# Reordered beginnings of the three cross attentions in an eight-stage decoder kernel

## What was changed

Tokens are loaded ahead of the first weights and context; constants needed only later move behind the first masks under a semaphore of their own. In layer 0 the order on PE becomes transposes, queries, gates, then keys, and the vector engine makes the first context's rest instead of GpSimd. The rounding of layer 2's weights and the row indices for layer 1, done by the vector engine at the start, move into the last batch of layer 0's attention, and the transposes of those weights into the mixture after it. In layers 2 and 3 some of the keys and values of the first batch are placed between the steps of the query projection. The scalar engine copies all six value groups of each attention's first batch, which the vector engine did. Banks are renumbered to suit. The arithmetic is the same.

```diff
         ATT = {0: 0, 2: 1, 3: 2}
-        QBANK = {0: (6, 7), 2: (6, 7), 3: (6, 3)}
+        QBANK = {0: (0, 1), 2: (1, 2), 3: (6, 3)}
+        FIRST_KEYS = {0: (4, 5, 6, 7, 0, 1), 2: (0, 1, 2, 3, 4, 5), 3: (0, 1, 2, 7, 0, 1)}
+        FIRST_VALUES = {0: (4, 6, 7, 4, 6, 7), 2: (0, 6, 7, 4, 6, 7), 3: (4, 6, 7, 4, 6, 7)}
+        START_IN, LATER_IN = 16 * 9, 16 * 10
         TURN = (4, 6, 7)
...
             split_weights(1, w0[:, 2])
-            context_rest(0, 0)
             queries(0, 0)
...
                 support_rest(0)
+                queries(3, 0)
                 context_rest(3, 1)
-                queries(3, 0)
                 support_rest(1)
...
-            sp.dma_start(w0[:, 1:3, :, :], A["w0"][:, 1:3]).then_inc(sem("wkv_in"), 16)
-            sp.dma_start(ctxT, A["ctxT"][0]).then_inc(sem("ctx_in"), 16)
+            sp.dma_start(ident2[:, 0:128], A["ident"]).then_inc(sem("const_in"), 16)
             sp.wait_ge(sem("x_cleared"), 1)
...
                 sp.dma_start(x[QP * (b % 2):QP * (b % 2) + NQ, b // 2, :], A["x"][b]).then_inc(sem("x_in"), 16)
-            for dst, name in ((ident2[:, 0:128], "ident"), (spread[:, :], "spread"), (headmask[:, :, :], "headmask"), (cols[:, :], "cols"),
-                              (w2n[:, :, :], "w2n"), (gw[:, :, :, :], "gw")):
-                sp.dma_start(dst, A[name]).then_inc(sem("const_in"), 16)
+            sp.dma_start(w0[:, 1:3, :, :], A["w0"][:, 1:3]).then_inc(sem("wkv_in"), 16)
+            sp.dma_start(ctxT, A["ctxT"][0]).then_inc(sem("ctx_in"), 16)
+            sp.dma_start(cols[:, :], A["cols"]).then_inc(sem("const_in"), 16)
+            sp.dma_start(headmask[:, :, :], A["headmask"]).then_inc(sem("const_in"), 16)
+            for m in (0, 4):
+                sp.dma_start(w0[:, m, :, :], A["w0"][:, m]).then_inc(sem("const_in"), 16)
+            sp.dma_start(spread[:, :], A["spread"]).then_inc(sem("const_in"), 16)
             sp.dma_start(ident2[:, 128:192], A["turned_ident"][:, 64:128]).then_inc(sem("const_in"), 16)
             sp.dma_start(ident2[:, 192:256], A["ident"][:, 64:128]).then_inc(sem("const_in"), 16)
-            for m in (0, 3, 4):
-                sp.dma_start(w0[:, m, :, :], A["w0"][:, m]).then_inc(sem("const_in"), 16)
             sp.dma_start(tg[:, :], A["gates"].partition_broadcast(128)).then_inc(sem("const_in"), 16)
-            sp.dma_start(seg, A["seg"].partition_broadcast(128)).then_inc(sem("const_in"), 16)
-            sp.dma_start(seg8[0:NB, 0, :], A["seg"].rearrange("(b q) -> b q", q=NQ)).then_inc(sem("const_in"), 16)
-            sp.dma_start(gseg[0:GR, :], A["gseg"]).then_inc(sem("const_in"), 16)
-            sp.dma_start(gidx[0:GR, 1:3, :], A["gconst"]).then_inc(sem("const_in"), 16)
-            for r in range(3):
-                sp.dma_start(rows[:, r, :], A["rows"][r].partition_broadcast(128)).then_inc(sem("const_in"), 16)
+
+            def later_loads():
+
+                sp.dma_start(w0[:, 3, :, :], A["w0"][:, 3]).then_inc(sem("later_in"), 16)
+                sp.dma_start(gw[:, :, :, :], A["gw"]).then_inc(sem("later_in"), 16)
+                sp.dma_start(w2T[:, :, :], A["w2n"]).then_inc(sem("later_in"), 16)
+                sp.dma_start(seg, A["seg"].partition_broadcast(128)).then_inc(sem("later_in"), 16)
+                sp.dma_start(seg8[0:NB, 0, :], A["seg"].rearrange("(b q) -> b q", q=NQ)).then_inc(sem("later_in"), 16)
+                sp.dma_start(gseg[0:GR, :], A["gseg"]).then_inc(sem("later_in"), 16)
+                sp.dma_start(gidx[0:GR, 1:3, :], A["gconst"]).then_inc(sem("later_in"), 16)
+                for r in range(3):
+                    sp.dma_start(rows[:, r, :], A["rows"][r].partition_broadcast(128)).then_inc(sem("later_in"), 16)
             def attention_loads(l):
                 def load_mask(i, bi):
...
                 load_mask(0, 0)
+                if l == 0:
+                    load_mask(0, 1)
+                    later_loads()
                 load_context(l, 1)
-                load_mask(0, 1)
+                if l:
+                    load_mask(0, 1)
                 for i in range(1, NB // 2):
...
+                def first_values(j):
+
+                    if j == 0 and l == 2:
+                        pe.wait_ge(sem("k_hi"), 6 * 8 * a + 1)
+                        pe.wait_ge(sem("k_lo"), 6 * 8 * a + 1)
+                    if j >= 3:
+                        pe.wait_ge(sem("v_ready"), 6 * 8 * a + (j - 2 if l != 2 or j > 3 else 1))
+                    value_group(0, j, FIRST_VALUES[l][j])
+
                 if part == "first":
...
                     for g in range(6):
+                        if l == 0 and g == 4:
+                            pe.wait_ge(sem("q_sb"), 1)
                         if l == 3:
...
                         else:
-                            key_group(0, g, g)
+                            key_group(0, g, FIRST_KEYS[l][g])
                     return
                 if part == "support keys":
-                    for g, bank in enumerate((0, 1, 2, 7, 0, 1)):
-                        if g < 4:
-                            pe.wait_ge(sem("sup_hi"), 6)
-                            pe.wait_ge(sem("sup_mid"), 6)
-                        else:
+                    for g in groups:
+                        if g >= 4:
                             pe.wait_ge(sem("k_hi"), 6 * 16 + g - 3)
                             pe.wait_ge(sem("k_lo"), 6 * 16 + g - 3)
-                        key_group(0, g, bank)
+                        key_group(0, g, FIRST_KEYS[l][g])
+                    return
+                if part == "first values":
+                    for j in groups:
+                        first_values(j)
                     return
...
                     pe.wait_ge(sem("gate_ready"), 2)
-                for c in range(NCH):
-                    for j in (2 * c, 2 * c + 1):
-                        if j >= 3:
-                            pe.wait_ge(sem("v_ready"), 6 * 8 * a + j - 2)
-                        value_group(0, j, TURN[j % 3])
-                        if j % 2 == 0:
-                            score_round(0, 0, c)
+                    score_round(0, 0, 0)
+                    first_values(0)
+                    first_values(1)
+                    score_round(0, 0, 1)
+                    first_values(2)
+                    first_values(3)
+                    score_round(0, 0, 2)
+                    first_values(4)
+                    first_values(5)
+                if l == 2:
+                    first_values(3)
+                    score_round(0, 0, 0)
+                    first_values(4)
+                    score_round(0, 0, 1)
+                    first_values(5)
+                    score_round(0, 0, 2)
+                if l == 3:
+                    first_values(0)
+                    score_round(0, 0, 0)
+                    first_values(1)
+                    first_values(2)
+                    score_round(0, 0, 1)
+                    first_values(3)
+                    first_values(4)
+                    score_round(0, 0, 2)
+                    first_values(5)
                 if l == 3:
...
                         up(c)
+                    if l == 0 and c == 0:
+                        turn_weights2()
                     for r in (0, 1) if c == 1 else (c,) if 2 <= c < N else ():
                         if r == first:
+                            if l == 0:
+                                pe.wait_ge(sem("w2T_sb"), 1)
                             probabilities_to_rows()
...
                 a = ATT[l]
+                if l == 2:
+                    attention(l, "first values", (0,))
+                if l == 3:
+                    attention(l, "support keys", (0,))
                 wait_T()
...
                     last.then_inc(sem("refT_psum"), 1)
+                    attention(l, "support keys", (1,))
                     pe.wait_ge(sem("refT_sb"), 2)
-                    attention(l, "support keys")
+                    pe.wait_ge(sem("sup_hi"), 6)
+                    pe.wait_ge(sem("sup_mid"), 6)
                     src = oT
...
                     last.then_inc(sem("ref_psum"), 1)
-                    pe.wait_ge(sem("ref_sb"), 1)
+                if l == 2:
+                    pe.wait_ge(sem("k_hi"), 6 * 8 * a + 3)
+                    pe.wait_ge(sem("k_lo"), 6 * 8 * a + 3)
                 wq = w0[:, 0] if l == 0 else w3[:, 1] if l == 3 else w2T[:, 0:2]
...
                 if l == 0:
-                    turn_weights2()
-                pe.wait_ge(sem("q_sb"), a + 1)
-                if l == 0:
                     for t in range(TT):
                         for k in range(KT):
-                            last = nc.tensor.matmul(P[5 + t // 2][:, D * (t % 2):D * (t % 2) + D],
+                            last = nc.tensor.matmul(P[2 + t // 2][:, D * (t % 2):D * (t % 2) + D],
                                                     hT[:, k, 128 * t:128 * t + 128], w0[:, 4, k, :],
...
```

(179 more changed lines are left out.)

13 lines of the change are left out of this document (removed).

## The computation

```python
x = x + tanh(g_xattn[0]) * L0_xattn(layernorm(x), ctx, mask, ...)   # q = rmsnorm(x) @ wq.T; k, v = ctx @ wk.T, ctx @ wv.T
x = x + tanh(g_ffn[0])   * L0_ffn(layernorm(x), ...)                # out = sigmoid(rmsnorm(x) @ wg.T) * (attention @ wo.T)
x = x + tanh(g_xattn[1]) * L1_xattn(layernorm(x), ctx, seg, ...)    # a window of 9 keys around a looked-up row
x = x + tanh(g_ffn[1])   * L1_ffn(layernorm(x), ...)
x = x + tanh(g_xattn[2]) * L2_xattn(layernorm(x), ctx, mask2, ...)  # q and output with 8-bit rounded tokens and weights
x = x + tanh(g_ffn[2])   * L2_ffn(layernorm(x), ...)
x = x + tanh(g_xattn[3]) * L3_xattn(layernorm(x), ctx, ...)         # sup = relu(ctx @ W_fc.T + b); ref = relu(x @ W_fc.T + b)
x = x + tanh(g_ffn[3])   * L3_ffn(layernorm(x), ...)                # q from ref, k and v from sup; result = ref + attention
# every attention: 16 heads of 16 columns, softmax(q k^T / 4 [+ mask]) v
```

## Baseline

| what | value |
|---|---|
| median of three runs | 1693.8 us (1693.49 to 1694.01) |
| profiled execution, its own time | 1692.18 us |
| its span in the profile | 1690.4 us |
| PE busy (matmul) | 1556.6 us, 92% |
| DVE busy | 1118.2 us, 66% |
| ACT busy | 945.3 us, 56% |
| POOL busy | 501.1 us, 30% |
| mean granted TensorE clock | 0.962 |

### One profiled run, no edit

One profiled execution on the slowest core, in us unless ns is written; L12 is line 12 of the kernel. 1 busy time (PEld: TensorE's weight loads), 2 busy tenths in 40 slices (PEclk: granted clock), 3 DMA queues, 4 the chain that ended last, 5 costly groups with the idle time before them and its releaser, 6 DMA issues. The chain is left out here.

```text
span 1690.4 us, 36433 instructions
## 1 busy us (share of the span) xinstructions
PE 1556.6 (92%) x14186; PEld 1291.0 (76%) x14186; DVE 1118.2 (66%) x2637; ACT 945.3 (56%) x1580; POOL 501.1 (30%) x498
## 2 busy tenths in 40 slices
PE   4899999998999888997999999989799999999977
PEld 3688888887985567885878888768578888888865
DVE  6777777766557544556776766766466667666755
ACT  3566666654544443543656656655355566755653
POOL 2222222205548501552222212105442323331012
PEclk9999999998999998998999999998999999999988
DMA  4111111005720203330110111031100111100020
GB/s 159 38 47 43 43 43 43 2 2 161 196 58 19 71 23 124 85 97 32 61 54 22 58 46 54 2 107 31 56 30 27 38 38 38 38 2 2 2 69 27
DMA packets 40481, 88.00 MB, mean 52 GB/s; under 512 B 7720, under 2 KB 28248, under 8 KB 37112
## 3 DMA queue, kind: packets, MB, share of 16 engines
q1 hardware_dynamic: 38120, 78.96, 14.7%
q0 software_dynamic: 2192, 6.72, 1.4%
HBM read 85.20 MB, written 0.46 MB: 51 GB/s over the span
## 5 line engine op out<-in xcount | busy, mean ns | idle before, releaser
L273 POOL TENSOR_TENSOR C<-area,C 128x750 fp32r<-128x750 f32 x96 | 173.1, 1822 | 364.8 <-ACT C L1228 364.8
L1284 ACT ACTIVATE area<-P 125x448 f32<-125x448 f32 x384 | 203.6, 541 | 97.1 <-PE P L737 95.6
L627 PE MATMUL P<-C,ws 128*128 128x500 f32 x864 | 220.7, 405 | 13.2 <-POOL C L273 12.7
L627 PEld LDWEIGHTS P<-C,ws 128*128 128x128 f32 x864 | 161.7, 194 | 49.9 <-issue 20.2
L1829 DVE COPY area<-P 125x448 f32<-125x448 f32 x192 | 119.5, 622 | 95.7 <-PE P L737 95.0
L627 PE MATMUL P<-ws,C 128*125 128x256 f32 x1152 | 145.6, 284 | 3.0 <-DVE flags L1652 1.8
L627 PEld LDWEIGHTS P<-ws,C 128*125 128x125 f32 x1152 | 138.2, 186 | 11.5 <-issue 7.5
L716 PE MATMUL P<-K,Qm 32*112 32x500 f32 x1728 | 138.5, 417 | 7.5 <-DVE v L1778 4.1
L755 PE MATMUL P<-area,v 125*32 125x112 f32 x4608 | 141.5, 263 | 0.7 <-ACT hT L1295 0.7
L755 PEld LDWEIGHTS P<-area,v 125*32 125x32 f32 x4608 | 106.0, 110 | 41.8 <-issue 17.5
L627 PE MATMUL P<-hs,wus_a 128*128 128x448 f32 x444 | 120.5, 393 | 3.1 <-POOL wus_b L321 2.6
(11 more groups left out here) (305 smaller groups left out, 3104.4 us busy)
## 6 DMA issues: line engine op xcount, KB each, us to landing
area<-in_ctxT SPq DMA_DIRECT2D x24, 1500.0 KB, 6.6
wu<-in_up SPq DMA_DIRECT2D x37, 256.0 KB, 2.9
wu<-in_up SPq DMA_DIRECT2D x36, 192.0 KB, 3.1
maskf<-in_mask SPq DMA_DIRECT2D x16, 328.1 KB
wd<-in_down SPq DMA_DIRECT2D x37, 128.0 KB, 2.1
win<-in_wo SPq DMA_DIRECT2D x4, 512.0 KB, 4.3
wd<-in_down SPq DMA_DIRECT2D x18, 96.0 KB, 2.3
maskraw<-in_mask SPq DMA_DIRECT2D x8, 187.5 KB
```

The lines of the kernel that those rows point to most:

```text
L273: nc.gpsimd.tensor_tensor(C[:, 1, o, c0:c0 + NCTX // 2], ctxT[:, o, c0:c0 + NCTX // 2], C[:, 0, o, c0:c0 + NCTX // 2].bitcast(F32), ALU.su ...
L627: ins = nc.tensor.matmul(out, w(wi, k), x(xi, k), start=first and j == 0, stop=last and j == 2)
L1284: nc.scalar.activation(PT[0:CT, p % 2, g, 0:4 * PR], P[TURN[g]][0:CT, 0:4 * PR], ACT.Copy).then_inc(sem("pt_act"), 1)
```

## Measured

Faster: a run takes 0.84% less time than it did.

| | before | changed |
|---|---|---|
| median | 1693.64 us (1691.26 to 1694.01, 4 runs) | 1677.42 us (1676.58 to 1679.21, 4 runs) |
| ratio, 95% interval | | 0.9916 (0.9902 to 0.993) |
| span of the profiled execution | 1690.4 us | 1676.1 us |

The account below looks back on a forecast made before the run. PE, busy 92% of the span, was taken to set the pace inside the batches, so starts gained stay gained. Gains of 1 + 2.5 + 9, about 12.5 us of 1693.8, gave 1681.5 us, range 1674 to 1689.

Parts of the forecast that it names:

- three terms: Gains summed by the prediction: layer 0 net 1 us, layer 2 2.5 us, layer 3 9 us.
- The term of 9 us: Layer 3's beginning: keys end near 1215 and values begin there instead of at 1223.80, about 9 us gained.
- the two waits that it priced: Layer 3's beginning: PE's waits of 2.84 and 1.76 us, forecast to vanish.
- The wait for the masked queries: Layer 3's beginning: forecast to vanish too, with no size of its own given.
- 5 us of gain at the start: Layer 0's attention, tokens first: first scores near 41 instead of 45 or 46, counted as 5 us gained.
- 2.5 us of loss in the last batch: Layer 0: rounding and row indices, some 7.5 us, enter DVE's last batch; a 5.23 us gap takes most.
- 1.5 us for the moved transposes: Layer 0's account: about 1.5 us paid back for the moved transposes.
- net 1 us gained: Layer 0: 5 us gained, less about 2.5 us in the last batch and about 1.5 us for transposes.
- 2 to 3 us of its filled waits: Layer 2: value groups fill waits of 1.76 and 2.16 us; scalar engine follows soon, 2 to 3 us survive.
- bring the maxima forward a little in layer 0: Layer 0's beginning: value copies leave DVE, which frees the maxima a little sooner; no separate size given.
- The feared side: Slower case: DVE block, transposes and late context lose 12 us against layer 3's 9 gained; 1697 us, slower chance 0.04.
- the context's later load: Slower case: 1.5 MB context behind the tokens lands late, eating layer 0's 5 us and 3 more.

## Afterwards

### Why the prediction was right on the total, and which terms missed

The prediction named a gain of 12.5 us made of three terms and a time of 1681.5 us; measured were 1677.4 us, a gain of 16.2 us by the medians and 14.3 us in the profiles.

**Main cause of the gain: layer 3's beginning, where PE's waits are filled with key groups.** The prediction said that this part brings about 9 us, because the queries are projected before most keys and the waits of 2.84 us for the support rests and 1.76 us for the queries vanish. The place and the mechanism are right: key groups stand in the waits. The kernel before with this part alone takes 1676.35 us against 1691.69, a ratio of 0.9916, the same as the whole change; the changed kernel with only this part put back as it was takes 1686.74 us against 1691.66, a ratio of 0.9972. By the traces the stretch from the token transposes to the first softmax transposes went from 54.4 us (51.2 us in a second kernel with the old order) to 41.3 us, as in all five profiles with the new order and no wait added. Of the 13.1 us, 7.8 are waits of PE: 0.9 for the turned tokens, 2.8 for the support rests, 2.1 for the reference's residual, 1.8 for the scaled queries and 1.8 for the masked ones, less a new one of 1.6 for the last key. The term of 9 us was too small by 4 us. It was counted up to the first values only, and there it is near, 28.5 us from the token transposes before and 18.8 us after; but the two waits that it priced make 4.6 us, and these 9.7 us are 6.0 of waits and 3.7 of PE's busy time. The wait for the masked queries, which it named without a price, and 1.6 us of busy time come behind the first values, 3.4 us together.

**The other 5.3 us are PE's busy time, and nearly all of it is the clock.** The prediction had no term for it. In the kernel before the granted clock was 0.91 in this stretch and PE was busy 43.7 us; in the changed kernel it was 1.00 and PE was busy 38.4 us for the same work. An estimate from these numbers: a mean of 0.91 over 54.4 us is 4.9 us short of the full clock; what makes the last 0.4 us was not looked into. The eight query matmuls show it in one row: 5.40 us before, 3.60 us after. Granted 0.91 is a mean of the two levels, 2.4 GHz and 1.2 GHz for a part of the stretch. It was 1.00 until the end of the idle time of 2.84 us, 0.83 during the keys right behind it and 0.76 during the queries behind the 2.11 us. How much is lost differs from run to run: with the same old order and the same waits the profile of the kernel with only this part put back also shows 0.83 behind the first of these waits but 1.00 behind the second, 0.97 in the mean, and 40.5 us. All six profiles of the new order show 1.00. The Trainium skill, page "TensorE: Matmul & The Clock Gate", Part 1, says that the array's clock follows how busy it has been, and that where it changes varies between runs of one kernel; the two profiles of the old order agree. A wait of 1.2 us put into the new order cost 1.4 us and left the clock at 1.00. A longer wait was never put into layer 3 by itself; but in layer 0's last batch the moved rounding adds one of 1.98 us, and there the granted clock was 0.91 or 0.92 in all five profiles with the rounding and 1.00 in the one with it left out and in the two where it had not been moved. So one added wait of 2 us went with a lower clock each time.

**Layer 0 comes out even, as forecast, of larger parts.** The prediction gave it 5 us of gain at the start, 2.5 us of loss in the last batch and 1.5 us for the moved transposes, net 1 us gained. The attention reaches its last batch's output transposes at 361.9 us instead of 366.4 (358.6 to 362.0 us in six profiles of the new start, 366.4 and 367.4 us in two of the old). The last batch then loses 3.1 us, because the row indices and the rounding, 7.5 us of the vector engine's time, stand in a gap of 5.2 us; with the rounding left out the stretch went back from 20.1 to 17.0 us, and the kernel to 1673.2 us against 1691.69. Of these 3.1 us the waits are 1.4 and the clock, 0.92 instead of 1.00, goes with the other 1.7, so the forecast of 2.5 us, which held only what exceeds the gap, came near partly by luck. The mixture loses 2.6 us against the kernel before, of which the eight moved transposes are 1.27 us of PE; in the second profile of the old layer 0 the mixture took 1 us longer, so this number is good to about 1 us. At the end of that mixture the kernel before stood at 506.2 us and a second old one at 508.2; the changed one stood at 507.3 and four others with its whole layer 0 between 503.6 and 507.5. The means are 507.2 and 505.4 us, so layer 0 as a whole is worth about 2 us, with a scatter as large. Layers 0 and 2 together, with layer 3's beginning as it was, gave a ratio of 0.9972 (0.9952 to 0.9992), some 5 us, yet on top of layer 3's part alone they added nothing that the intervals, some 4 us to either side, could show.

**Layer 2 brings less than was forecast.** The prediction let 2 to 3 us of its filled waits survive. With its beginning put back as before the kernel takes 1675.4 us, a ratio of 0.9901, no slower than the changed one, and its second softmax transposes come 26.9 us after the token transposes, against 26.6 us. This step was mis-sized: the term is about 0.4 us up to there in these two profiles, whose clocks were 0.99 and 1.00, and about 1.4 us over the whole attention by the means of three profiles of the old order (351.1 to 352.2 us) and five of the new (349.0 to 350.8 us). The scalar engine's order decides there, exponentials, then four context copies of 3 us in sum, then the probability copies that PE waits for; PE gets there earlier and waits 1.84 us instead of 0.45. That the profile before showed 29.5 us for the same part went again with the clock, 0.88. Here the clock is no matter of the order: it was between 0.88 and 1.00 under either.

**The scalar engine's copies** were said to bring the maxima forward a little in layer 0; that was not tested by itself. In layer 3 they bring nothing up to the first softmax transposes: with the vector engine copying the values the stretch is 41.27 us against 41.30.

**The sum.** In the two profiles layer 3's beginning gained 13.1 us against 9 forecast, layer 2's attention 2.2 against 2.5 (of which the order's own part is about 1.4), layer 0 lost 1.1 against 1 gained, and the other stretches differ by 0.1 us in sum, together 14.3 us. PE's busy time over the whole span is nearly the same before and after (1556.6 and 1555.6 us), since the 5.3 us less in layer 3 stand against more in other places: 1.6 us in layer 0's last batch, 2.5 us in its mixture, of which 1.27 are the moved transposes, and 1.2 us in layer 2's attention. The feared side did not come true: the vector engine's block in the last batch cost 3 us and not 7.5, and the context's later load held up nothing, the first copy out of it started at 14.93 us, well before PE needed it at 28.9.

### What to carry to other kernels

A pipeline's gain lies at its beginnings, where the first batch has nothing to hide in; list PE's waits there with what ends each, and see which independent groups of matmuls (keys that need no queries) could stand in them. A head start gained ahead of a stage survives only if the engine that paces its first batch starts earlier too; in layer 2 it was the scalar engine, and most of PE's gain turned into a later wait. Work moved "into a gap" has to be smaller than the gap: 7.5 us put into 5.2 us cost 3.1 us, more than the difference, as the clock fell behind the new wait.

### What the runs showed of the hardware

Two profiles of the same instructions in the same order differed by 3.2 us in one stretch of 54 us through the granted clock alone (0.91 and 0.97), and two of layer 2's beginning by 2.5 us (0.88 and 0.99). A wait of 1.98 us added in layer 0's last batch went with a granted clock of 0.91 or 0.92 in five profiles of five, against 1.00 in three without it; one of 1.2 us added in layer 3 left it at 1.00. A saved wait can therefore be worth more than itself where the clock had been falling, here 13.1 us for 7.8 us of waits, and a profile of one run overstates or understates it; the comparison of runs put the same part between 9.5 us (taken out) and 14.2 us (put in alone), each good to some 4 us.
